# Second attention of a two-layer decoder: reciprocal sums spread by DMA and multiplied in on GpSimd

**Profiler page.** How to read it: one execution, slowest core, us unless ns; L and a number is a source line. 1 busy time by engine, 2 the same in 40 slices (tenths; PEclk the granted TensorE clock), 3 DMA queues, 4 the chain that set the end, 5 groups by cost and what they waited for, 6 DMA issues and landing times.

```text
span 355.1 us, 6516 instructions; the slowest of 8 cores (351.7 to 355.1 us)
## 1 busy us (share of the span) xinstructions
PE 334.7 (94%) x2408; PEld 252.0 (71%) x2408; DVE 243.8 (69%) x518; ACT 194.6 (55%) x373; POOL 169.9 (48%) x143
## 2 busy tenths in 40 slices
PE   6999999999999999998898999998999999999994
PEld 2665566555567888798776898776777777766994
DVE  3867687766713699778697988746677777724555
ACT  3484586555550167263188999376456655533320
POOL 2145867999695464110064413450555666652301
PEclk9899999999999999999999999999999999999999
DMA  7988001110010610001254100022111211200000
GB/s 174 253 252 272 22 22 25 30 30 22 20 34 19 194 44 3 2 0 32 61 104 104 44 15 2 1 49 51 42 29 46 51 42 41 52 1 2 3 0 15
DMA packets 18839, 19.55 MB, mean 55 GB/s; under 512 B 7851, under 2 KB 15480, under 8 KB 18296
## 3 DMA queue, kind: packets, MB, share of 16 engines
q1 hardware_dynamic: 18664, 19.01, 20.3%
q10 hardware_dynamic: 144, 0.13, 0.1%
HBM read 12.64 MB, written 1.18 MB: 39 GB/s over the span
## 4 chain that ended last, share of the span: by engine, by line
PE 76%; DVE 9%; DMA 4%; ACT 3%; POOL 3%; issue 3%; SPq 1%; DVEq 0%; POOLq 0%; ACTq 0%
PE ps L560 71%; POOL arena L422 2%; PE ps L1006 2%; DMA arena<-wvA_dram 2%; PE ps L677 2%; DVE res L1754 2%; PE ps L583 1%; DMA arena_r<-k_scratch 1%; DMA k_scratch<-arena 1%; DVE arena_r L1525 1%; DVE stats L1461 1%; ACT att_w L1350 1%; ACT arena L1269 1%; ACT arena L1373 0%; POOL gl L510 0%
## 5 line engine op out<-in xcount | busy, mean ns | idle before, releaser
L560 PE MATMUL ps<-arena_r 64*128 64x512 f32 (+4 forms) x608 | 106.8, 369 | 4.4 <-DMA arena_r<-k_scratch 1.5
L560 PEld LDWEIGHTS ps<-arena_r 64*128 64x128 f32 (+2 forms) x608 | 70.5, 185 | 28.0 <-issue 12.5
L1269 ACT ACTIVATE arena<-ps 128x1024 f32<-128x1024 f32 (+1 forms) x56 | 53.8, 965 | 37.3 <-PE ps L560 35.0
L422 POOL TENSOR_TENSOR arena<-arena 128x1024 f32<-128x1024 f32 x23 | 54.8, 2380 | 15.8 <-ACT arena L1269 13.6
L560 PE MATMUL ps<-wD_h,wqB_h 128*128 128x384 f32 x230 | 54.2, 343 | 0.0
L1548 DVE TENSOR_REDUCE minus_max<-ps 128x1 f32<-128x512 f32 x64 | 39.3, 682 | 19.9 <-PE ps L560 19.8
L560 PE MATMUL ps<-arena 128*64 128x512 f32 (+2 forms) x288 | 50.3, 483 | 0.0
L1415 ACT ACTIVATE arena<-ps,negm 128x512 f32<-128x512 f32 x64 | 43.1, 716 | 2.3 <-DVE negm L1823 2.3
L560 PEld LDWEIGHTS ps<-wD_h,wqB_h 128*128 128x128 f32 x230 | 41.5, 191 | 2.8
L1823 DVE TENSOR_REDUCE negm<-ps 128x1 f32<-128x512 f32 x64 | 39.8, 680 | 5.1 <-PE ps L560 5.1
L560 PE MATMUL ps<-keyh,att_w 128*128 128x256 f32 (+2 forms) x128 | 35.7, 344 | 1.0 <-DVE arena_r L1525 0.6
(11 more groups left out here) (218 smaller groups left out, 578.3 us busy)
## 6 DMA issues: line engine op xcount, KB each, us to landing
arena_r<-arena_r SPq DMA_DIRECT2D x16, 148.0 KB, 2.4
gate_up<-gate_up_dram SPq DMA_DIRECT2D x1, 2304.0 KB, 13.6
over_all<-over_sum SPq DMA_DIRECT2D x56, 32.0 KB, 1.9
downF<-downF_dram SPq DMA_DIRECT2D x1, 1152.0 KB, 16.4
arena_r<-q_scratch SPq DMA_DIRECT2D x4, 256.0 KB
arena_r<-k_scratch SPq DMA_DIRECT2D x8, 128.0 KB
arena_r<-arena_r SPq DMA_DIRECT2D x16, 64.0 KB, 2.0
arena<-wvA_dram SPq DMA_DIRECT2D x2, 256.0 KB, 6.6
```

The source lines that it names most:

```text
L422: nc.gpsimd.tensor_tensor(acc[p % 2], first, pt[(TT * p + k) % SLOTS], ALU.add).then_inc(s["padd"], 1)
L560: return pe.matmul(out, lhsT, rhs, start=start, stop=stop, skip_group_check=True)
L1269: nc.scalar.activation(pt[i % SLOTS][0:n, 0:2 * width].rearrange("p (hh t) -> p hh t", hh=2), ps[0:n, bank:bank + 2, 0:width], ACT.Exp, sc ...
```

**Timings so far.**

| what | number |
|---|---|
| median of 3 runs | 355.36 us |
| profiled execution, its time | 356.86 us |
| its span, slowest core (all cores) | 355.1 us (351.7 to 355.1) |
| TensorE busy | 334.7 us, 94% |
| VectorE, ScalarE, GpSimd busy | 243.8, 194.6, 169.9 us |
| turn 3 of stage "E", first score matmul to that of turn 4 | 275.10 to 284.53 us |
| score step 0 of turn 4 and its first maximum tile (10 matmuls) | start 284.53, 1.47 us |
| VectorE's reduction of that tile | starts 286.05 |
| GpSimd: sum of exponentials 128x1024, then 128x512, then 77x512 | 2.37, 1.27, 1.26 us |
| TensorE makes the sums of pair 2, in turn 3 | starts 276.50 |
| GpSimd starts the addition that they need | 274.13 |

**Task.**

```python
x = _layernorm(x + _L0_attn_ref(x, ...))
x = _layernorm(x + _L0_xattn_ref(x, ctx_1024, ...))
x = _layernorm(x + _L0_ffn_ref(x, ...))
x = _layernorm(x + _L1_attn_ref(x, ...))
x = _layernorm(x + _L1_xattn_ref(ctx_1024, x, ...))
x = _layernorm(x + _L1_ffn_ref(x, ...))
...
# _L1_xattn_ref
q = ln @ Wq
k, v = jnp.split(jnp.concatenate([xn, ln], axis=-2) @ Wkv, 2, axis=-1)
logits = jnp.einsum('bhld,bhsd->bhls', q * scale, k * scale)
w = jax.nn.softmax(logits, axis=-1)
out = jnp.einsum('bhls,bhsd->bhld', w, v)
return out.transpose(0, 2, 1, 3).reshape(B, L, INNER) @ Wo
```

**Modification.** For head pairs 0 to 5 of stage "E", the product with `pick` (`over_rows`) and VectorE's normalisation are dropped. SyncE spreads the reciprocals by eight transfers per pair, ahead of its key copies, and GpSimd multiplies them in, between its additions. Pairs 6 and 7 stay as they were. The first attention (stage "A") works in this way for seven of its pairs already. The wait of `max_rows` on the normalisation becomes one on the reciprocal.

```diff
-        SPREAD_BY_DMA = {"A": PAIRS - 1, "E": 0}
+        SPREAD_BY_DMA = {"A": PAIRS - 1, "E": PAIRS - 2}
...
             for p in range(PAIRS):
+                if 3 <= p < SPREAD_BY_DMA["E"] + 3:
+                    spread_over("E", p - 3)
                 for hh in range(2):
                     sp.wait_ge(s["k_hi"], 2 * p + hh + 1)
...
+            spread_over("E", SPREAD_BY_DMA["E"] - 1)
...
                 nc.gpsimd.tensor_tensor(acc[0], pt[i % SLOTS], pt[(i + 1) % SLOTS], ALU.add).then_inc(s["padd"], 1)
+                if p >= 2:
+                    normalise("E", p - 2)
                 pool.wait_ge(s["padd"], 3 * p + 1)
...
                 add_probs_E(p)
                 if p >= 2:
                     gate_up_lo(p - 2)
+            normalise("E", SPREAD_BY_DMA["E"] - 1)
             gate_up_lo(5)
...
                     if stage == "E" and p >= 2:
-                        pe.wait_ge(s["norm"], p - 1)
+                        pe.wait_ge(s["recip"], p - 1)
...
                         max_tile(p + 1, 2)
-                        if p >= 1:
-                            over_rows(p - 1)
                         score(p, 2)
...
-                        if p >= 1:
+                        if p - 1 >= SPREAD_BY_DMA["E"]:
                             normalise(p - 1)
```

**After the run.** The edit cost 1.3% of the run time.

The changed kernel took 359.63 us, median of 4 runs (359.00 to 360.94), against 355.14 us of the kernel before beside it: ratio 1.0126, 95% interval 1.0099 to 1.0153. It is slower by about 4.5 us. The profiled execution took 360.21 us, with a span of 358.4 us on its slowest core.

The account below looks back on a forecast made before the run. Turns were taken as held by VectorE's reduction behind the third maximum tile, though TensorE is nearly always busy. 355.4 + 0.7 (turns) + 1.1 (end) - 0.2 (removed work) = 357.0 us, range 355.3 to 359.4.

Parts of the forecast that it names:

- the loop that makes the turns longer: Second attention: reciprocal, eight issues, key copy's landing, maximum tile, reduction, next reciprocal; about 9.6 us against a 9.43 us turn.
- the first term: Second attention: eight transfers ahead of the key copy in SyncE's queue use up its slack; 0.15 us in five turns, 0.7 us.
- The removed work: Second attention: dropping TensorE's product and VectorE's normalisation mostly lengthens TensorE's wait; at most 0.1 us per turn, 0.2 us off the sum.
- GpSimd's product in the turns: Second attention: GpSimd's added product per pair, about 0.65 us, fits ahead of the sums, which have 1.1 us to spare.
- The end of the stage: End of second attention: pair 5's late normalisation holds up chunk 5 of the output projection; about 1.1 us added.
- The other side: Cheap issues leave the key copy undelayed, earlier key conversion shortens turns: 354.1 us; chance of faster by over 0.2%: 0.12.

**Why the prediction was wrong.**

The direction was right, and so was the loop that makes the turns longer; its size was not. Forecast were 357.0 us, 355.3 to 359.4 us, and the kernel took 359.63 us against 355.14 us. Stretches are means over eight cores.

- **Main cause.** Eight transfers stand ahead of the key copies in SyncE's in-order queue, so each copy leaves late and TensorE waits for it. It was forecast as the first term, at 0.7 us over five turns of the attention (one turn is one head pair); it measured 2.9 us (50.18 us against 47.27 us). That is the mis-sized step. In 39 of 40 such turns of the changed kernel, five on each of eight cores, the turn was as long as its eight issues plus 4.93 to 4.98 us. With only the transfers added to the kernel before, the five turns took 51.48 us and the kernel 359.50 us, 1.1% more. With the transfers moved behind the key copies, the reciprocals kept in two places and pair 5 normalised earlier, they took 47.24 us, as before.
- **Where the 0.7 us failed.** The forecast added up the loop from one reciprocal to the next at about 9.6 us, 0.15 us over the turn of 9.43 us. Measured were 9.84 us on the slowest core, and 9.90 us in the mean of four of the turns, so these cost 0.45 us each. It had priced eight issues at 8 times 0.586 us, the duration of one; from issue to issue it was 0.61 us, and with the step to the copy 4.97 us passed where it had 4.8. The kernel before showed this already: in its first attention eight issues of 0.586 us started 0.63 us apart, between 51.0 and 55.4 us. The tile started 2.65 us after the copy's issue, where the forecast had 2.4 us for landing and up to 0.2 us to the tile. In a loop with no slack, such small errors more than double the charge.
- **The first turn.** It cost 1.1 us more than before, and the forecast had charged it as any other. One of its eight issues was long (on core 7 0.97 us, so 5.30 us for the eight; on core 4 1.46 us). The line that the forecast took its 0.586 us from has a longest issue of 1.409 us beside it. Why an issue is at times that long, no run shows.
- **The removed work.** TensorE's product of 0.61 us and VectorE's 0.42 us, six times, were forecast to be worth 0.2 us in all. With them removed and nothing put in their place, so that these pairs were left undivided, the kernel took 356.07 us against 355.61 us (ratio 0.9996 to 1.0049) and the five turns 47.22 us against 47.27 us. TensorE waited six times 0.4 us for VectorE's reduction instead. Right.
- **GpSimd's product in the turns.** Forecast to fit ahead of the sums (0.65 us into 1.1 us). It took 0.72 us, and with it in place but the key copies ahead of the transfers, and two places for the reciprocals, the turns took 9.45 us as before. Right.
- **The end of the stage.** Forecast was 1.1 us, because pair 5's normalisation stands behind a weight product. The last stretch grew by 0.89 us (7.40 against 6.51 us). With that normalisation put ahead of the weight product and nothing else changed, it was 6.51 us again. Right, a little large: the two times that the forecast names, 316.3 us for the normalisation's end and 315.4 us for the chunk's start before, are already only 0.9 us apart.
- **The other side.** Faster was to come from cheaper issues of half the size and from ScalarE's earlier key conversion. The issues cost not under 0.47 us but 0.575 us (median) at 16 KB, hardly less than the 0.586 us at 32 KB, and the conversion did come earlier in its turn (3.42 us after the reciprocal's start instead of 4.07 us), but no turn was shorter by it.

The stage lost 3.8 us in its stretches; the timed runs say 4.5 us with an interval of 3.5 to 5.4 us, and 3.8 us in the mean of the cores, so they ask for no further cause. The Trainium skill ("DMA: Bandwidth & Descriptors", "Issuing engines are not separate DMA queues") says that the sequencer's time to start a DMA is usually small beside the DMA itself. For these small transfers it isn't small in this trace: one took 0.61 us from issue to issue and landed 1.8 us (median) after it, so that eight held the queue for 4.87 us.

**What to carry to other kernels.**

Before adding transfers to a queue that is read in order, find the next transfer in it that someone waits for, and add up the whole loop through it, in number of issues and not in bytes, and with the step from issue to issue and not the duration of one. Where that loop comes out at the length of the turn or above it, every error in it counts in full. A product on a busy engine just ahead of a wait that another engine ends can be free; taking it away brought nothing here. Where a buffer goes to a slower consumer and its transfers start later, its next writer waits; a second place cured that. The last pair's transfers must not stand behind others.

**What the runs showed of the hardware.**

- The time of an issue hardly fell with size: 0.575 us (median) for 16 KB and 0.586 us for 32 KB, from the same lines of the program on one core. On the even-numbered cores eight issues of 16 KB took 4.98 us, on the odd-numbered ones 4.87 us, in nearly every turn. Single issues took up to 1.80 us.
- With the transfers placed late and a single place for the reciprocals, moving eight issues by some places in one queue cost 18 us of 355 us (373.74 us), through VectorE's program order and a granted clock that fell to 0.50 behind TensorE's waits.
- A wait of TensorE can cost more than itself. After TensorE idled 1.73 us for pair 5, its granted clock was 0.58 of full speed over the next 3 us, a mean between the levels of 1.2 and 2.4 GHz; after 1.47 us in another kernel it was 0.61 and 0.53 over the next 4 us. But waits of the same length did not always do it: of the 11 waits of 1.4 to 2.1 us in this attention, in the kernel with only the transfers added and the one with two places, five were followed by a clock of 0.50 and six, the longest among them, by 1.00. After the six waits of 0.4 us in the kernel with only the work removed, no turn was longer. The Trainium skill ("TensorE: Matmul & The Clock Gate", "What's actually happening") says that the gate follows how busy the array has been and that 1.2 GHz is its idle state. These traces agree in that the clock fell only behind waits; why one wait was followed by the lower level and its like was not, no run here shows.
